# Head of a value stage in a graph network: distances in fp32, work reordered on four engines, bias in later rounds

## What was changed

- Distances: five copies by ScalarE put the transposed rows into XF in fp32 (all five tiles now), and each distance block is a plain fp32 matmul of XF with the anchors, 20 in place of 60 fp32r ones; the anchors' rounding and rest on GpSimd go. XF was written by one VectorE addition of XTh and XTl.
- The squares for the norms move behind the rounding of XTh on ScalarE.
- The output products o2 use the slots of ov1, and their vector parts come ahead of the scalar parts. ScalarE copies ov1 ahead of the Exp and Ln of the scalar part, and rounds the first two operands of duo 0 ahead of all that.
- GpSimd computes the rests of duo 0's operands in three parts: B11 and T1, then the anchors, then T2 and B22, then, once XN is there, T3, B21 and T4. The bias row is added to X in duo 1 (three tiles) and in the last duo but one (two tiles).
- VectorE splits the row sums (Sl) after attn's first two operations; PE's wait for `sq_ready` moves to the products of B21 in duo 0; only attn's first two columns are multiplied ahead of the first reads, the other 126 after three reads.

```diff
@@ -125,6 +125,9 @@
     SLOT[UNITS[n]] = 3 - (n - NUMBER[("xwl", 0)]) % 2
 for m in range(len(TILES)):
     SLOT[("proj2", m)] = m % 2
+SLOT[("dist", 0)] = 2
+for m in range(len(TILES)):
+    SLOT[("o2", m)] = SLOT[("ov1", m)]
 SLOT_USER = {u: max((e for e in range(n) if SLOT[UNITS[e]] == SLOT[u]), default=None) for n, u in enumerate(UNITS)}
 
 
@@ -335,14 +338,12 @@
                 ov1T = sb("ov1T", [128, 3, NT], F32, s)
             Sh = sb("Sh", [128, 4, 2, 2 * P], F32R, late)
             Sl = sb("Sl", [128, 4, 2, 2 * P], F32R, late)
-            XF = sb("XF", [128, K, 4 * P], F32, late)
+            XF = sb("XF", [128, K, T * P], F32, late)
             SF = sb("SF", [128, 4, 2, 2 * P], F32, late)
 
             anchors = sb("anchors", [128, K, ANCHORS], F32, late)
             anchorsq = sb("anchorsq", [128, K, ANCHORS], F32, late)
             anchorm = sb("anchorm", [128, K, ANCHORS], F32, late)
-            anchorh = sb("anchorh", [128, K, ANCHORS], F32R, late)
-            anchorl = sb("anchorl", [128, K, ANCHORS], F32R, late)
             onesP = sb("onesP", [128, P], F32, late)
             scales = sb("scales", [P, 1, ANCHORS], F32, late)
             lengths = sb("lengths", [P, 1, ANCHORS], F32, late)
@@ -351,6 +352,7 @@
             attn = sb("attn", [P, T, ANCHORS], F32, late)
             attnmax = sb("attnmax", [P, T], F32, late)
             attnsum = sb("attnsum", [P, T], F32, late)
+            sb("below_OPh", [128, 8], F32, late)
             OPh = sb("OPh", [128, OPERANDS, 2, D], F32R, late)
             OPl = sb("OPl", [128, OPERANDS, 2, D], F32R, late)
         filters = nc.dram_tensor("filters", (P, GROUPS * GT, 128), F32, kind="Internal").ap()
@@ -759,23 +761,36 @@
             pool.wait_ge(t_summed, 2)
             g.tensor_tensor(TS[:, 3], raw[:, 0, 2:4], TS[:, 1], ALU.subtract).then_inc(t_summed, 1)
 
+            def operand_lower(m, parity, j):
+
+                pool.wait_ge(op_upper, OPERANDS * m + j + 1)
+                g.tensor_tensor(OPl[:, j], operand_source(j, parity), OPh[:, j].bitcast(F32), ALU.subtract).then_inc(op_lower, 1)
+
+            for j in (B11, T1):
+                operand_lower(0, 0, j)
             pool.wait_ge(anchors_loaded, 32)
             g.memset(onesP[:], 1.0)
             g.tensor_tensor(anchorsq[:], anchors[:], anchors[:], ALU.mult)
             g.tensor_scalar(anchorm[:], anchors[:], -2.0, 1.0, ALU.mult, ALU.mult).then_inc(anchors_step, 1)
-            pool.wait_ge(anchors_step, 1)
-            g.tensor_copy(anchorh[:], anchorm[:]).then_inc(anchors_step, 1)
-            pool.wait_ge(anchors_step, 2)
-            g.tensor_tensor(anchorl[:], anchorm[:], anchorh[:].bitcast(F32), ALU.subtract).then_inc(anchors_step, 1)
+            for j in (T2, B22):
+                operand_lower(0, 0, j)
+            pool.wait_ge(xn_ready, 4 * T)
+            for j in (T3, B21, T4):
+                operand_lower(0, 0, j)
+
+            def add_bias(tiles):
+
+                pool.wait_ge(rows3_loaded, LANDED)
+                g.tensor_tensor(X[:, tiles], X[:, tiles], rows[:, 2:3, :].to_broadcast([P, tiles.stop - tiles.start, D]), ALU.add).then_inc(x_bias3, 1)
 
             def operand_lowers(m, parity, _):
-                for j in range(OPERANDS):
-                    pool.wait_ge(op_upper, OPERANDS * m + j + 1)
-                    g.tensor_tensor(OPl[:, j], operand_source(j, parity), OPh[:, j].bitcast(F32), ALU.subtract).then_inc(op_lower, 1)
-                if before(m, 1):
-                    pool.wait_ge(xn_ready, 4 * T)
-                    pool.wait_ge(rows3_loaded, LANDED)
-                    g.tensor_tensor(X[:], X[:], rows[:, 2:3, :].to_broadcast([P, T, D]), ALU.add).then_inc(x_bias3, 1)
+                if not before(m, 1):
+                    for j in range(OPERANDS):
+                        operand_lower(m, parity, j)
+                if isinstance(m, int) and m == 1:
+                    add_bias(slice(0, 3))
+                if isinstance(m, int) and m == DUOS - 2:
+                    add_bias(slice(3, T))
             for_duos(pool, operand_lowers)
             split_weight(WEIGHT["out_W"])
 
@@ -992,21 +1007,8 @@
                         act.wait_ge(distance_ready, HOT_S * n + i + 1)
                         a.activation(hotE[:, q, HOT_V + i, :], distance[:, i], ACT.Relu, bias=ones[0:P, 0:1], scale=-1.0).then_inc(hot_s, 1)
             for_chunks(act, rounds)
-            u = ("os1", 0)
-            wait_filled(u)
-            a.activation(halves(absT[:]), slot(u)[:, :, 0:HN], ACT.Abs, scale=0.125).then_inc(s_abs, 1)
-            act.wait_ge(s_abs, 1)
-            a.activation(absT[:], absT[:], ACT.Exp, scale=-1.0).then_inc(s_exp, 1)
-            act.wait_ge(s_exp, 1)
-            a.activation(absT[:], absT[:], ACT.Ln, scale=0.5, bias=halfc[:, 0:1]).then_inc(s_ln, 1)
-            for c in range(3):
-                u = ("ov1", c)
-                wait_filled(u)
-                a.activation(halves(ov1T[:, c]), slot(u)[:, :, 0:HN], ACT.Copy, scale=0.125).then_inc(drained_s, 1)
-
-
-            def operand_uppers(m, parity, half):
-                for j in range(OPERANDS):
+            def operand_uppers(m, parity, half, operands=range(OPERANDS)):
+                for j in operands:
                     if j == B11:
                         act.wait_ge(v_loaded[parity], 16 * (half + 1))
                     if j in (T1, T2, T3, T4):
@@ -1016,15 +1018,31 @@
                     a.activation(OPh[:, j], operand_source(j, parity), ACT.Copy).then_inc(op_upper, 1)
 
             act.wait_ge(scattered, NB * NCH)
-            operand_uppers(0, 0, 0)
+            operand_uppers(0, 0, 0, (B11, T1))
+            u = ("os1", 0)
+            wait_filled(u)
+            a.activation(halves(absT[:]), slot(u)[:, :, 0:HN], ACT.Abs, scale=0.125).then_inc(s_abs, 1)
+            for c in range(3):
+                u = ("ov1", c)
+                wait_filled(u)
+                a.activation(halves(ov1T[:, c]), slot(u)[:, :, 0:HN], ACT.Copy, scale=0.125).then_inc(drained_s, 1)
+            act.wait_ge(s_abs, 1)
+            a.activation(absT[:], absT[:], ACT.Exp, scale=-1.0).then_inc(s_exp, 1)
+            act.wait_ge(s_exp, 1)
+            a.activation(absT[:], absT[:], ACT.Ln, scale=0.5, bias=halfc[:, 0:1]).then_inc(s_ln, 1)
+            operand_uppers(0, 0, 0, range(T2, OPERANDS))
             layer_std(3)
-            act.wait_ge(anchors_step, 3)
+            act.wait_ge(anchors_step, 1)
             for j in range(T):
-                act.wait_ge(xn_ready, 3 * T + j + 1)
+                u = ("xt3", j)
+                wait_filled(u)
+                turned = slot(u)[:, 0, 0:K * P].rearrange("p (k n) -> p k n", k=K)
+                a.activation(XF[:, :, tile_columns(j)], turned, ACT.Copy).then_inc(s_copied, 1)
+                upper(u, XTh[:, :, tile_columns(j)], turned)
+            for j in range(T):
                 if j:
                     act.wait_ge(norms_ready, j)
                 a.activation(square[:], XN[:, j], ACT.Square, accum_out=normsq[:, j:j + 1]).then_inc(norms_ready, 1)
-            transposed_upper("xt3")
             for n, j in enumerate((0, 1, 3, 2)):
                 act.wait_ge(s_summed, n + 1)
                 a.activation(Sh[:, j], SF[:, j], ACT.Copy).then_inc(s_upper, 1)
@@ -1083,7 +1101,7 @@
                     u = (stage, j)
                     c = slice(j * P, (j + 1) * P)
                     ins = slot(u)[:, 0, 0:K * P].rearrange("p (k n) -> p k n", k=K)
-                    if j == T - 1:
+                    if j == T - 1 and stage in ("xt0", "xt1"):
 
                         dve.wait_ge(upper_ready, splits(u))
                         link(v.tensor_tensor(XTl[:, :, c], ins, XTh[:, :, c].bitcast(F32), ALU.subtract))
@@ -1489,9 +1507,7 @@
             v.tensor_copy(lengths[:, 0], slot(u)[0:P, 0, 0:ANCHORS]).then_inc(drained_v, 1)
             transposed_rest("xt3")
 
-            wait_drained(dve, ("xt3", T - 1))
-            v.tensor_tensor(XF[:], XTh[:, :, 0:4 * P].bitcast(F32), XTl[:, :, 0:4 * P].bitcast(F32), ALU.add).then_inc(s_copied, 1)
-            dve.wait_ge(s_copied, 1)
+            dve.wait_ge(s_copied, T)
             x11, x12 = XF[:, 0:2, 0:2 * P], XF[:, 2:4, 0:2 * P]
             x21, x22 = XF[:, 0:2, 2 * P:4 * P], XF[:, 2:4, 2 * P:4 * P]
             v.tensor_tensor(SF[:, 0], x21, x22, ALU.add).then_inc(s_summed, 1)
@@ -1500,10 +1516,6 @@
             dve.wait_ge(s_summed, 2)
             v.tensor_tensor(SF[:, 3], x12, SF[:, 1], ALU.subtract).then_inc(s_summed, 1)
             v.tensor_tensor(SF[:, 2], x11, x21, ALU.subtract).then_inc(s_summed, 1)
-            for n, j in enumerate((0, 1, 3, 2)):
-                dve.wait_ge(s_upper, n + 1)
-                v.tensor_tensor(Sl[:, j], SF[:, j], Sh[:, j].bitcast(F32), ALU.subtract).then_inc(s_lower, 1)
-
             u = ("dist", 0)
             wait_filled(u)
             dve.wait_ge(norms_ready, T)
@@ -1514,6 +1526,9 @@
```

(41 more changed lines are left out.)

## The computation

```python
# end of the message passing: agg_s (n,64), agg_v (n,64,3); w_f2o2_* are 128x128
s = agg_s @ w_f2o1_s
v = einsum("nfc,fb->nbc", agg_v, w_f2o1_v)
s = softplus(s) - log(2)
x = x + (concat of s @ w_f2o2_s and of v's three parts @ w_f2o2_v, scaled)
# linear attention's rows are added to x as well, then the value stage
xn = layernorm(x)                                    # (n, 512)
dist = norm(xn[:, None] - positions)                 # (n, 128); the kernel uses
                                                     # |xn|^2 + |positions|^2 - 2 xn @ positions.T
attn = softmax(scales / (dist + 0.1))                # (n, 128)
y = sum over a of attn[:, a] * (xn @ value_weight[a])  # 128 products 512x512
out = x + y @ out_W + out_b
```

## Baseline

| | |
|---|---|
| time, median of 3 runs | 2522.67 us (2522.32 to 2525.54) |
| the profiled execution's own time | 2526.19 us |
| its span | 2524.4 us |
| mean granted clock of TensorE | 0.974 |
| PE busy | 2397.8 us (95%) |
| DVE busy | 1785.0 us (71%) |
| ACT busy | 919.9 us (36%) |
| POOL busy | 1603.8 us (64%) |
| chain that ended last | PE 87%, DVE 8%, ACT 2%, issue 1%, POOL 1% |

### One profiled run, no edit

The page is one execution under the profiler, slowest core; times in us unless marked ns, Lnnn a source line. Parts: engine busy times, 40 slices in busy tenths (PEclk is TensorE's granted clock), DMA queues, the critical chain, the costliest instruction groups (busy, mean ns, idle before and its releaser), DMA issues.

```text
span 2524.4 us, 34180 instructions
## 1 busy us (share of the span) xinstructions
PE 2397.8 (95%) x11520; PEld 1997.5 (79%) x11520; DVE 1785.0 (71%) x2593; ACT 919.9 (36%) x1124; POOL 1603.8 (64%) x721
## 2 busy tenths in 40 slices
PE   6989978888999799999999999999999999999999
PEld 6878867776899677777777777777777777777777
DVE  8983236647999677777777777777777777777775
ACT  3741226622899523223223223232332332232321
POOL 0023413228888657777777777777777777777773
PEclk9998979989999789999999999999999999999999
DMA  3014120023434102121212121212121212122211
GB/s 79 17 54 156 46 67 18 1 71 74 122 88 117 50 34 95 72 100 66 100 66 100 66 100 66 100 66 100 66 100 66 100 68 98 71 95 77 89 66 38
DMA packets 49888, 190.87 MB, mean 76 GB/s; under 512 B 13301, under 2 KB 17912, under 8 KB 33445
## 3 DMA queue, kind: packets, MB, share of 16 engines
q1 hardware_dynamic: 35728, 177.90, 20.2%
q0 software_dynamic: 13200, 10.75, 2.0%
q10 hardware_dynamic: 900, 1.44, 0.2%
HBM read 177.54 MB, written 12.35 MB: 75 GB/s over the span
## 4 chain that ended last, share of the span: by engine, by line
PE 87%; DVE 8%; ACT 2%; issue 1%; POOL 1%; DMA 0%; SPq 0%; ACTq 0%; DVEq 0%; POOLq 0%
PE PS L1612 25%; PE PS L1614 25%; PE PS L1613 25%; PE PS L1875 4%; PE PS L1876 4%; PE PS L1690 2%; DVE hotS L1106 1%; DVE hotD L1107 1%; DVE negmax L1324 1%; PE PS L1627 1%; DVE XTl L1079 0%; ACT XTh L792 0%; PE PS L1754 0%; DVE PTl L1338 0%; POOL Wl L684 0%
## 5 line engine op out<-in xcount | busy, mean ns | idle before, releaser
L1562 DVE SCALAR_TENSOR_TENSOR XN<-PS,attn,XN 125x512 f32<-125x512 f32 x1083 | 805.6, 749 | 441.0 <-PE PS L1614 432.5
L774 POOL TENSOR_TENSOR OPl<-TS,OPh 128x1024 fp32r<-128x1024 f32 x256 | 676.8, 2644 | 117.3 <-ACT OPh L1016 117.3
L774 POOL TENSOR_TENSOR OPl<-RAW,OPh 128x1024 fp32r<-128x1024 f32 x192 | 554.9, 2890 | 274.7 <-ACT OPh L1016 274.6
L1612 PE MATMUL PS<-OPh,XTh 128*125 128x512 f32 x1280 | 507.1, 396 | 2.0 <-DVE attn L1516 2.0
L1614 PE MATMUL PS<-OPh,XTl 128*125 128x512 f32 x1280 | 505.6, 395 | 0.0
L1613 PE MATMUL PS<-OPl,XTh 128*125 128x512 f32 x1280 | 503.3, 393 | 0.0
L1016 ACT ACTIVATE OPh<-TS 128x1024 fp32r<-128x1024 f32 x256 | 271.8, 1062 | 529.0 <-PE PS L1614 519.0
L1016 ACT ACTIVATE OPh<-RAW 128x1024 fp32r<-128x1024 f32 x192 | 203.9, 1062 | 581.0 <-PE PS L1614 581.0
L1612 PE MATMUL PS<-OPh,Sh 128*125 128x512 f32 x1024 | 404.8, 395 | 4.2 <-DVE XN L1559 4.2
L1614 PE MATMUL PS<-OPh,Sl 128*125 128x512 f32 x1024 | 403.9, 394 | 0.0
L1613 PE MATMUL PS<-OPl,Sh 128*125 128x512 f32 x1024 | 402.6, 393 | 0.0
(11 more groups left out here) (313 smaller groups left out, 3362.4 us busy)
## 6 DMA issues: line engine op xcount, KB each, us to landing
RAW<-in_values SPq DMA_DIRECT2D x64, 2048.0 KB
filters<-filt SPq DMA_DIRECT2D x14, 672.0 KB
fil<-filters SPq DMA_DIRECT2D x11, 840.0 KB
Wraw<-in_ffn SPq DMA_DIRECT2D x4, 1024.0 KB, 5.8
Wraw<-in_L_q SPq DMA_DIRECT2D x2, 1024.0 KB, 5.1
Wraw<-in_L_k SPq DMA_DIRECT2D x2, 1024.0 KB, 8.6
Wraw<-in_L_v SPq DMA_DIRECT2D x2, 1024.0 KB, 8.8
gatW<-nodes,dstI POOLq DMA_INDIRECT x90
```

Of the source, the lines that this page charges most:

```text
L774: g.tensor_tensor(OPl[:, j], operand_source(j, parity), OPh[:, j].bitcast(F32), ALU.subtract).then_inc(op_lower, 1)
L1562: v.scalar_tensor_tensor(out=XN[:, t], in0=PS[0:P, bank, :], scalar=w, in1=XN[:, t], op0=ALU.mult, op1=ALU.add).then_inc(v_added, 1)
L1612: mm(dst, lh, rh, start=start, stop=False, skip_group_check=resumed)
```

## Forecast, written ahead of the run

The prediction took the serial chain of the head, ahead of PE's unchanged stream of value products, to bound the gain: 14 us to attn's first operation + 1 from the vector outputs + 1 in the tail = 16 us, so 2507 us, range 2502 to 2512.

## On the chip

The edit hardly moved the run time (-0.47%).

| | before | changed |
|---|---|---|
| time, median | 2522.67 us | 2512.25 us |
| ratio changed / before, 95% interval | | 0.9953 (0.9939 to 0.9966) |
| profiled execution, time | 2526.19 us | 2512.50 us |
| its span | 2524.4 us | 2510.6 us |
| mean granted clock | 0.974 | 0.977 |

The changed kernel is faster, by about 0.5%. Its executions lie from 2508.32 to 2512.50 us, those of before from 2521.99 to 2525.54 us. The medians differ by 10.4 us; the interval of the ratio, times 2522.67, is 8.6 to 15.4 us.

What follows compares the result with a forecast made beforehand.

Steps and rivals of the forecast that it cites:

- That the head is a serial chain, and that PE's stream behind it is untouched: Head behind the scatter: norm, transposes, distances, attn in series; a microsecond taken there should be one of the span.
- The output products, their vector parts first: Front of the head: vector outputs first may bring the row updates forward by 0 to 2 us, say 1.
- The norm's first row 2 us sooner: Front of the head: with GpSimd's splits held back from the layer norm, its first row comes 2 us sooner.
- From the norm to attn's first operation, 14 us less: Middle of the head: attn's first operation at about 876 instead of 890.19, the norm's 2 us included.
- 7 us were forecast: Middle of the head: 7 us from XN's start to ScalarE's last copy.
- 4 us of squares: Middle of the head: 4 us for ScalarE's squares after the last copy, before attn's first operation.
- the 4 to 8 us that were given: Distances: 20 fp32 matmuls at 0.2 to 0.4 us each, most of them under ScalarE's copies.
- The squares behind the copies: Middle of the head: four squares (3 us) stood ahead of XTh's first rounding and now follow it.
- The tail, a gain of 1 us: End of the head: last multiplication (2.94 us) shrinks to two columns; less a possible stall and Sl's splits, 1 us gained.
- The stall of 1 to 2 us: Tail: the rest of the last multiplication, after three reads, may stall PE 1 to 2 us.
- The feared loss: PE behind the head: clock stays low for some 80 more matmuls, 0.43 not 0.24 us, giving back 15 us: 2522 us.

## Afterwards

### Why the prediction was right, and where it missed

The prediction was 2507 us, a gain of 16 us, with a range to 2512; the median is 2512.25 us, just past that end, and the direction was right. The main cause of the measured gain is that the distance computation no longer sets the length of the serial chain ahead of the value products. Before, 60 fp32r matmuls stood alone on it for 12.9 us, at a granted clock of 0.50. Now 20 fp32 matmuls run beside ScalarE's work and VectorE's row sums. Put back alone, the old distance part lengthened the head from 48.15 to 54.86 us; put alone into the kernel before, the new one shortened the head from 62.59 to 55.66 us. That is 6.7 to 6.9 us of the 14.44 us by which the head became shorter, the largest single part and just under half; the other half came from the reorderings. (The head is the stretch from the end of the scatter to PE's resumption of the value products.)

Two limits of this result. The whole times show it only in part: the kernel before with the new distance part alone had a ratio of 0.9973, 4 to 9 us less, but the changed kernel with the old distances had 0.9952, no slower than the changed kernel's 0.9953, which was measured on another occasion. And most of the price is, by estimate, that of the low clock: with the old distances put back, VectorE had no work for the last 4.65 us before they ended. Had those 60 products run at 1.00, by estimate some 2 us of the 6.7 us would have been left.

Point by point:

- **That the head is a serial chain, and that PE's stream behind it is untouched.** Right for this change. From PE's resumption to the end the span has 1617.8 us before and 1617.9 us after. It is not a rule: in the six other traces it took 1616.3 to 1619.1 us.
- **The output products, their vector parts first: 1 us, of 0 to 2.** It gave 1.78 us: the first update of X came 10.49 us behind the scatter's end instead of 12.27. With that part undone the head grew by 2.47 us, of which 0.6 us came from distance products at a lower clock.
- **The norm's first row 2 us sooner with GpSimd held back.** Right: the first transpose started 0.69 us behind the start of the norm's first row, and 2.80 us before. With GpSimd's order and the bias put back the five rows took 6.22 us, not 2.37, and the head grew by 2.88 us.
- **From the norm to attn's first operation, 14 us less.** It was 13.4 us (attn's first operation 30.98 instead of 46.20 us behind the scatter's end, less the 1.78 us of the output products). ScalarE's last rounding ended 6.8 us behind the start of the norm's rows; 7 us were forecast. What followed was counted as 4 us of squares and took 5.2 us: VectorE's row sums bound it, the first of which was held for about 1.9 us beside a GpSimd operation. The old distances had run at a granted clock of 0.50, which is 1.2 GHz; the new ones had 1.00, which is 2.4 GHz, and took 4.63 us, within the 4 to 8 us that were given. Most of them were to run under ScalarE's copies; in fact 1.2 us did, and the rest ran beside the squares and the first row sum.
- **The squares behind the copies.** Put back first, they made the head 50.92 us, 2.77 us longer. About 1.8 us of that came from distance products at a granted clock of 0.71 instead of 1.00 (6.42 us instead of 4.63); without it the squares would have cost about 1 us, an estimate.
- **The tail, a gain of 1 us.** This is the step that failed. From attn's first operation to PE's resumption it took 16.39 us before and 17.17 us after, a loss of 0.8 us. The prediction took the 2.94 us of the last multiplication of attn for the cost of its 640 elements, and expected two columns of it, 10 elements, to be nearly free. They took 2.27 us. An operation of 640 elements of the same kind took 0.83 us a little earlier in either kernel. Both times the multiplication ran beside GpSimd's first rest of the next duo, which had started 0.09 us ahead of it; with GpSimd held until VectorE's first read the same operation took 0.17 us and the head fell to 45.96 us. Sl's splits cost 1.46 us (from the square root to the reciprocal 2.76 us instead of 1.30), and the shorter multiplication saved 0.66 us. The stall of 1 to 2 us that the prediction set aside for the other 126 columns did not come: they took 0.80 us, and the stream kept its length.

The multiplication before the change, and the GpSimd operation beside it (start us, us, engine, line, operation, where L1527 is the multiplication):

```profile
901.96 2.34 POOL L774 TENSOR_TENSOR OPl<-RAW,OPh 128x1024 fp32r<-128x1024 f32 x1 [24.89 <-ACT OPh L1016]
902.05 2.93 DVE L1527 TENSOR_TENSOR attn<-attn,attnsum 125x640 f32<-125x640 f32 x1
```

The trace put the sum at 1.8 + 13.4 - 0.8 = 14.4 us for the head, against 16 forecast; the tail alone was off by 1.8 us, in the other terms small misses nearly cancel. What the medians show beyond that is not settled: they differ by 10.4 us, with an interval of 8.6 to 15.4 us that holds the 14.4. The work ahead of the head, the same in all kernels, ended anywhere from 838.1 to 844.6 us in eight traces, and fifteen later executions of the kernel before had a median of 2525.84 us, 3.2 us above the one used here.

The four parts that were undone one at a time (distances, GpSimd's order with the bias, squares, output products) add up to 6.71 + 2.88 + 2.77 + 2.47 = 14.83 us, close to the 14.44 us. That closeness is partly luck, since some 2.4 us of the sum are distance products at a lower clock, and the loss in the tail is in none of the four. The order of Sl and the small multiplication were not tried alone, and their prices are read from the traces. The feared loss, a granted clock that stays low for 80 more matmuls, did not come: after PE's resumption the matmuls were 0.43 us apart for 2.9 us and then 0.23 us, before and after the change alike, and the stream's length did not change.

How VectorE's waits came about can be told from the rows. They hit operations whose inputs both lie in SBUF (the row sum, the multiplication), and the norm's rows, while subtractions that read PSUM (XTl) took their usual 0.68 us beside a running GpSimd operation. The Trainium skill, page "SBUF — State Buffer", section "SBUF: two separate sides", states that VectorE and GpSimd share a pair of ports under an exclusive lock, that a VectorE operation with two SBUF inputs needs it against a GpSimd operation that reads SBUF, and that the one that comes second fully blocks; this trace agrees (ten elements per partition, 2.27 us beside GpSimd and 0.17 us without).

### What to carry to other kernels

When a chain ahead of a full engine is serial, look for the work on it that feeds only a side branch and uses an engine alone, and let it run while other engines prepare; here that shortened the head by 6.7 us, and undoing one of three reorderings cost 2.5 to 2.9 us each. Look at the granted clock of such work as well, as by estimate most of those 6.7 us were due to it. Before a long VectorE row is priced by its elements, compare it with its neighbours of like shape (2.93 us against 0.83 us here) and look at what GpSimd ran at its start: an operation of ten elements can cost nearly as much as one of 640. Judge a gain of this kind by the length of its own stretch in the trace, as work upstream that nobody touched moved by 6 us from run to run. Then look at the stretch behind it too: with GpSimd held, PE resumed 2.19 us sooner, but it ran at the lower clock for longer and gave 1.2 us of that back.

### What the runs showed of the hardware

- 60 fp32r matmuls of 128 columns took 12.9 us, 0.21 us each, at a granted clock of 0.50, which didn't rise in that time, though PE was busy for 12.83 of the 12.90 us. 40 records of the 20 fp32 ones took 4.63 us at 1.00, 6.42 us at 0.71 and 6.83 us at 0.65. How the clock stood at that moment decided about 2 us of the head where the products bounded attn. Why it rose earlier in one kernel than in another was not tested; in two traces that do the same work up to there it rose about 3 us apart.
- After PE's pause at the end of the head its matmuls of 512 columns were 0.43 us apart (granted clock 0.50) for 2.9 us in the changed kernel and for 5.5 us with GpSimd held, and 0.23 us apart (1.00) behind that.
- A GpSimd subtraction of 1024 elements per partition (2.34 to 2.37 us) held a VectorE multiplication of 10 elements for 2.1 us and a row sum for 1.9 us, and none of the five subtractions of the changed kernel that read PSUM (0.68 us each, all beside a GpSimd operation).
